# Row maxima of two attention heads searched side by side on the two 64-row halves of TensorE, in a four-layer kernel on eight cores

## The chip, the cores and the metric

The kernel is one program on one Trainium2 chip. It runs on all 8 cores, each with its own data: four batches of 1024 tokens, and two cores for a batch. The time is that of the slowest core in device microseconds (us), and the median over several executions is compared. The engines are named as the profile names them: PE is TensorE (PEld its weight loads), DVE is VectorE, ACT is ScalarE, POOL is GpSimd, SP is SyncE, which issues most DMAs.

## The reference, cut to what matters

The program computes four layers one after the other, each an attention-like part and a mixture of experts: a state-space scan, a linear attention, and two softmax attentions (layers 2 and 3). Only the last two are touched. Each has 16 heads of 8 numbers, 1024 keys, and a layer width of 128:

```python
scores = q @ k.T            # per head: 1024 queries (512 a core in layer 3) x 1024 keys, 8 numbers a head
p = softmax(scores)         # layer 3: scaled, and causal
out = p @ v                 # then the output projection, and the layer's experts (top 4 of 16; top 2 of 8)
```

## The kernel before

**Stacks.** A head has only 8 numbers, so queries and keys are split into three bf16 parts each (high, middle, low), and all nine products of a query part and a key part are stacked on the contraction: 9 blocks of 8 rows, ROWS = 72 rows. Tile `kst` holds the stacked keys and tile `qst` the stacked queries, `[75, 16 heads, columns]`. Three more rows, 72 to 74, hold ones in `kst` and in `qst` the negated row maximum of each query, in three bf16 parts. One matmul over 75 rows thus gives score minus maximum. Class `Stacks` (L2280 on) issues the DMAs that fill the tiles from two scratch tensors in DRAM, a group of GH = 4 heads at a time: `load(queue, hg)` issues 3 DMAs for the queries (L2313) and 9 for the keys (L2322).

**Search ("find").** The maxima must be known before the scores are used. So each score tile is computed twice. First the search (function `find`, L2889): `matmul(slot, qst[0:72, h, q0:q0+128], kst[0:72, h, k0:k1])` gives 128 queries x up to 512 keys in a bank of the ring; DVE takes its maximum (function `take`: L3008, or L3003 with the causal mask in layer 3) and so empties the bank. Layer 2 has 8 such tiles for a head and 32 heads (16 heads for each of two chunks of 512 queries), layer 3 has 6 for a head and 16 heads: 352 in all. After a head's last tile DVE reduces the partial maxima (L3014), POOL negates them and splits them into three parts in five small operations (L2841 to L2846), PE turns them into rows (the "turn", L2880, also in the ring), DVE copies the rows (L2997), and POOL's DMA (L2854) puts them into `qst`.

**Scores and sums.** Then, for each of 8 key blocks of 128, the four heads of a group are scored (function `scores`, L2906: 128 keys x 512 queries over 75 rows, three score banks), ACT takes the exponentials (L2959), and four matmuls with 32 columns each add probabilities times values (function `add_up`, L2925, fp32, written to four quarters of one bank). In layer 3 each score is followed by a small matmul that adds the causal mask (L2909).

**The ring.** PSUM has 8 banks: 3 of the ring, 3 for scores, one accumulator of the sums (`acc`) and one of the experts (`e_acc`). Searches, turns and the expert gates (L1859 in both layers, and the transposes and tiles of layer 3) take the ring's three banks in turn, in the order of the program. An entry must wait until the entry three places earlier is emptied: `pe.wait_ge(self.emptied, self.at[entry] - self.size + 1)`.

**The order of the work.** `attention_order` writes one list of events that PE, DVE, ACT and POOL all follow. Its list `finds` has the search tiles of head 0, 1, 2 and so on, with the turn of a head behind the fourth tile of the next. The searches up to the turn of head 3 and four tiles of head 4 come first (the lead); the others are spread over the passes, so that in a pass, which scores one group of heads in 8 groups of four scores and a sum (here called a group of the pass), the searches of the next group of heads and of the first head behind it are done. Between them stand the expert steps. Each pass waits at its scores for the maxima rows of its heads (`mrow_in`).

Of the kernel before, what the change touches and what calls it, by code (L numbers as in the profile page):

```python
# [2277 lines left out]
class Stacks:  # L2278
# [3 lines left out]

    def __init__(self, io, sb, sem, scratch, queries):
# [6 lines left out]
        self.count = (NPART + NPART * NPART) * 16  # L2290
# [13 lines left out]
    def heads(self, hg):  # L2304

        return max(hg * GH, 1), (hg + 1) * GH

    def load_queries(self, queue, hg):

        (h0, h1), queries, rows = self.heads(hg), self.queries, NPART * HD  # L2310
        src = bass.AP(self.scratch[0].tensor, h0 * queries, [[NH * queries, rows], [1, (h1 - h0) * queries]])
        for b in range(NPART):
            queue.dma_start(self.q[b * rows:(b + 1) * rows, h0:h1, :].rearrange("r h t -> r (h t)"), src  # L2313
                            ).then_inc(self.loaded[hg], 16)

    def load_keys(self, queue, hg, part):

        h0, h1 = self.heads(hg)
        src = bass.AP(self.scratch[1].tensor, (part * HD * NH + h0) * L, [[NH * L, HD], [1, (h1 - h0) * L]])
        for b in range(NPART):  # L2320
            rows = slice((part * NPART + b) * HD, (part * NPART + b + 1) * HD)
            queue.dma_start(self.k[rows, h0:h1, :].rearrange("r h t -> r (h t)"), src).then_inc(self.loaded[hg], 16)  # L2322

    def load(self, queue, hg):

        self.load_queries(queue, hg)
        for part in range(NPART):
            self.load_keys(queue, hg, part)

    def wait(self, eng, h):  # L2330
# [3 lines left out]
        elif h == 1 or h % GH == 0:  # L2334
            eng.wait_ge(self.loaded[h // GH], self.count)

    def sync_ones(self, sp):
        sp.dma_start(self.k[ROWS:ROWS + NPART, :, :], self.io["ones_rows"]).then_inc(self.ones_in, 16)
# [277 lines left out]

def attention_order(n_pass, widths, tiles, side_steps, blocks, early, late_downs, lead_slot, lead_weight, lead_start):
# [106 lines left out]
def attend(nc, io, tag, out_weights, vst, stacks, num, den, causal, router, side, scale=1.0, queries=L, accs=None, lead=LEAD_PLAIN):  # L2724
# [8 lines left out]
    MR = NPART  # L2733
# [11 lines left out]
    with stage(nc, "a" + tag) as (sb, ps, sem):  # L2745
# [17 lines left out]
        for e in order:  # L2763
            if e[0] == "find":
                entries.append(finds[e[1]])
# [20 lines left out]
        def head_of(n):  # L2786

            it, hh = divmod(n, GH)
            return it // NG, it % NG * GH + hh

        with nc.engines() as block:
# [44 lines left out]
            def _(pool):  # L2836
                def split_maxima(n):
                    hh = n % GH
                    step = Steps(pool, pool_steps, n * 4)
                    wait_apart(pool, max_ready, n + 1)  # L2840
# [8 lines left out]
                def move_maxima(n):  # L2849
# [3 lines left out]
                    rows = qst[ROWS:ROWS + MR, h, qc * CH:(qc + 1) * CH].rearrange("r (k q) -> r k q", q=P)  # L2853
# [4 lines left out]
                for e in order:  # L2858
# [4 lines left out]
                    elif e[0] == "find" and finds[e[1]][0] == "tile" and finds[e[1]][2] == tiles[-1]:  # L2863
                        split_maxima(finds[e[1]][1])
# [8 lines left out]
            def _(pe):  # L2873
                def find(i):
                    what, n, tile = entry = finds[i]
                    ring.wait_free(pe, entry)
                    slot = ring.bank(entry)
                    if what == "turn":
                        pe.wait_ge(mparts_ready, n + 1)
                        pe.transpose(slot.bitcast(BF16)[0:NPART * QC, 0:P],  # L2880
# [554 lines left out]
```

## Time and profile before

| what | value |
|---|---|
| median of 3 runs | 1109.85 us (1101.6 to 1114.35) |
| the profiled execution, whole | 1103.64 us |
| its span on the slowest core | 1101.8 us |
| spans of the 8 cores | 1094.8 to 1101.8 us |
| granted TensorE clock, mean of a core | 0.93 to 0.938 |
| PE busy | 961.2 us (87% of the span) |
| DVE busy | 680.0 us (62%) |
| ACT busy | 507.7 us (46%) |
| POOL busy | 257.3 us (23%) |

The 1.8 us between the span and the execution's own time lie outside the first and last instruction. All times of the trace are from the span's start. Layer 2's attention runs from about 588 to 871 us, layer 3's from about 909 to 1077 us. A busy PE is not PE at its peak: a matmul's time in the records runs from its start to its modelled end, and the next one starts before that. So the distance between starts says what a matmul costs where PE is full.

### The profile page before, as it was taken

The page shows a single profiled execution, that of the slowest core. Times are in us where ns is not written, and L with a number is a line of the kernel's source. Part 1 is how long each engine was busy: PE and PEld are TensorE (multiplying, and loading weights), DVE is VectorE, ACT ScalarE, POOL GpSimd, SP SyncE. Part 2 cuts the span into 40 slices and gives each one's busy share as a digit, 9 for nine tenths or more (in the row PEclk, how much of TensorE's full clock was granted, in tenths as well). Part 3 has the DMA queues.
Part 4 walks back from the last instruction along what each step waited for, and adds up shares of the span by engine and source line. Part 5 has one row for each costly group of instructions (what it writes and reads, how often), then busy time and mean ns, then how long its engine had stood idle before and what let it go on. Part 6 is the DMA issues. An engine that isn't in the chain of part 4 may idle for free.

```text
span 1101.8 us, 12533 instructions; the slowest of 8 cores (1094.8 to 1101.8 us)
## 1 busy us (share of the span) xinstructions
PE 961.2 (87%) x4017; PEld 418.6 (38%) x4017; DVE 680.0 (62%) x1234; ACT 507.7 (46%) x882; POOL 257.3 (23%) x413
## 2 busy tenths in 40 slices
PE   7887878888999999999995799999998666899971
PEld 4332222455444444444462222222222142466641
DVE  6769999685444444444446767777784375767603
ACT  4556666522335333533344356566566350244540
POOL 0036676320000000000002522233322014333211
PEclk9988999999999999999998779999999785899985
DMA  4308000003997776777326056000000156534200
GB/s 116 79 0 254 34 1 0 3 1 72 268 223 149 153 153 139 152 153 152 77 43 158 21 106 127 6 6 6 6 6 6 69 119 190 140 114 130 80 22 27
DMA packets 35634, 98.16 MB, mean 89 GB/s; under 512 B 10513, under 2 KB 19282, under 8 KB 28290
## 3 DMA queue, kind: packets, MB, share of 16 engines
q1 hardware_dynamic: 30856, 83.55, 32.5%
q0 software_dynamic: 4208, 13.01, 3.9%
q10 hardware_dynamic: 504, 0.80, 0.4%
q8 instruction: 32, 0.52, 0.2%
q14 instruction: 34, 0.28, 0.1%
HBM read 89.31 MB, written 6.29 MB: 87 GB/s over the span
## 4 chain that ended last, share of the span: by engine, by line
PE 59%; DVE 14%; issue 10%; ACT 7%; POOL 5%; DMA 3%; SPq 2%; POOLq 1%; ACTq 0%; PEld 0%; PEldq 0%; DVEq 0%
PE f_pg L1337 13%; PE f_acc L1307 13%; PE a_acc L2925 7%; PE a_ring L2889 6%; PE a_score L2906 5%; DVE ms_hs L797 3%; PE a_ring L2160 2%; ACT ms_decay L741 2%; DVE a_mx L3008 2%; PE a_e_acc L1875 1%; PE l_prod L1071 1%; ACT ms_c_sb L746 1%; PE a_ring L1859 1%; DMA e_kst<-scratch2k 1%; PE a_ring L2176 1%
## 5 line engine op out<-in xcount | busy, mean ns | idle before, releaser
L2959 ACT ACTIVATE a_prob<-a_score 128x512 f32<-128x512 f32 (+3 forms) x384 | 185.1, 547 | 122.6 <-PE a_score L2906 78.9
L3008 DVE TENSOR_REDUCE a_mx<-a_ring 128x1 f32<-128x512 f32 x288 | 186.6, 684 | 41.6 <-PE a_ring L2889 40.4
L1390 ACT ACTIVATE f_sg<-f_pg 128x512 f32<-128x512 f32 x162 | 95.2, 597 | 156.2 <-PE f_pg L1337 155.1
L1462 DVE TENSOR_TENSOR f_hid<-f_slot,f_sg 128x512 f32<-128x512 f32 x120 | 82.8, 693 | 122.4 <-PE f_acc L1307 110.5
L2889 PE MATMUL a_ring<-e_kst,e_qst 72*128 72x512 bf16 x352 | 136.5, 403 | 13.0 <-DVE a_mx L3003 3.4
L2906 PE MATMUL a_score<-e_qst,e_kst 75*128 75x512 bf16 (+3 forms) x384 | 134.9, 367 | 8.1 <-ACT a_prob L2959 4.7
L1337 PE MATMUL f_pg<-xn,early 128*128 128x512 f32 x216 | 111.6, 602 | 3.0 <-SPq L81 3.0
L1307 PE MATMUL f_acc<-f_hid,early 128*128 128x512 f32 x216 | 110.3, 592 | 0.0
L2925 PE MATMUL a_acc<-a_prob,vst 128*32 128x512 f32 (+3 forms) x768 | 95.1, 568 | 0.1
L2348 POOL MEMSET vst<- 128x2048 f32 x2 | 3.6, 1804 | 340.3 <-PEq L81 340.3
L2889 PEld LDWEIGHTS a_ring<-e_kst,e_qst 72*128 72x128 bf16 x352 | 34.8, 101 | 125.8 <-DVE a_mx L3008 68.1
L774 POOL TENSOR_TENSOR ms_hc<-ms_hs,ms_c_sb 128x1024 f32<-128x1024 f32 x31 | 73.1, 2358 | 31.8 <-DVE ms_hs L797 31.8
L690 PE MATMUL ms_p_y<-ms_hc,ident 128*128 128x512 f32 x124 | 60.4, 610 | 3.0 <-POOL ms_hc L774 2.2
L1337 PEld LDWEIGHTS f_pg<-xn,early 128*128 128x128 f32 x216 | 40.9, 191 | 56.3 <-issue 55.4
L741 ACT ACTIVATE ms_decay<-delta,a_neg 128x512 f32<-128x512 f32 x64 | 43.9, 687 | 39.0 <-DVE ms_hs L797 39.0
L1307 PEld LDWEIGHTS f_acc<-f_hid,early 128*128 128x128 f32 x216 | 41.0, 190 | 51.7 <-issue 50.5
L2906 PEld LDWEIGHTS a_score<-e_qst,e_kst 75*128 75x128 bf16 x384 | 37.9, 100 | 51.2 <-ACT a_prob L2959 21.5
L1337 PE MATMUL f_pg<-xn,f_late 128*128 128x512 f32 x108 | 55.1, 592 | 0.0
L1462 DVE TENSOR_TENSOR f_hid<-r_slot,f_sg 128x512 f32<-128x512 f32 x40 | 27.1, 691 | 45.0 <-PE f_acc L1307 30.2
L1307 PE MATMUL f_acc<-f_hid,f_late 128*128 128x512 f32 x108 | 54.3, 592 | 0.0
L2854 POOL DMA_DIRECT2D e_qst<-a_mrow x48 | 29.5, 616 | 96.4 <-DVE a_mrow L2997 96.4
L1892 ACT ACTIVATE e_th<-a_ring 128x512 f32<-128x512 f32 x25 | 14.9, 597 | 69.2 <-PE a_ring L1859 35.3
(430 smaller groups left out, 1432.3 us busy)
## 6 DMA issues: line engine op xcount, KB each, us to landing
f_slot<-table SPq DMA_DIRECT2D x60, 512.0 KB, 7.1
r_slot<-table SPq DMA_DIRECT2D x20, 512.0 KB, 7.1
early<-in_e_w SPq DMA_DIRECT2D x6, 1152.0 KB, 16.4
wide<-table SPq DMA_DIRECT2D x48, 128.0 KB, 5.5
f_late<-in_e_w SPq DMA_DIRECT2D x3, 1152.0 KB, 22.4
e_qst<-scratch2q SPq DMA_DIRECT2D x9, 192.0 KB
e_kst<-scratch2k SPq DMA_DIRECT2D x27, 64.0 KB
e_kst<-scratch3k SPq DMA_DIRECT2D x27, 64.0 KB
```

The lines of the kernel that those rows point to most:

```text
L690: mm = pe.matmul(cut(p_y, c), ident[:, :], cut(hc[:, m % BUF, :], c), start=(m % NS == 0), stop=False, skip_group_check=True)
L741: act.activation(cut(decay, c), at(delta, h * L + c * CH, CH), ACT.Exp, scale=a_neg[:, h, n:n + 1]).then_inc(decay_ready, 1)
L774: pool.tensor_tensor(hc[:, m % BUF, :], hs[:, m % BUF, :], c_sb[:, m % 2, :], ALU.mult).then_inc(hc_ready, 1)
L1307: pe.matmul(acc[:, c, :], weight(r, 1), hid[:, k % BUF, :], start=(r == 0), stop=(r == NB - 1)).then_inc(down_mm, 1)
L1337: pe.matmul(pg[:, k % GATES, :], weight(r, 0), cut(xn, c), start=True, stop=True).then_inc(gate_mm, 1)
L1390: act.activation(sg[:, k % BUF, :], pg[:, k % GATES, :], ACT.Silu).then_inc(sg_ready, 1)
L1462: dve.tensor_tensor(hid[:, k % BUF, :], experts.slot(n)[:, r % QUAD, :], sg[:, k % BUF, :], ALU.mult).then_inc(hid_ready, 1)
L2889: mm = pe.matmul(slot[:, 0:k1 - k0], qst[0:ROWS, h, q0:q0 + P], kst[0:ROWS, h, k0:k1], start=True, stop=True)
L2906: mm = pe.matmul(slot[:, 0:CH - lo], kst[:, h, g * P:(g + 1) * P], qst[:, h, qc * CH + lo:(qc + 1) * CH], start=True, stop=True)
L2925: mm = pe.matmul(acc[32 * hh:32 * hh + 32, lo:CH], vst[:, g, h0 + hh, :], prob[:, g % 2, hh, lo:CH], start=(g == 0), stop=(g == KT - 1), s ...
L2959: act.activation(prob[:, g % 2, hh, lows[g]:CH], score[:, n % NSC, 0:CH - lows[g]], ACT.Exp, scale=scale).then_inc(prob_ready, 1)
L3008: dve.tensor_reduce(mx[:, hh, qt, half:half + 1], slot[:, 0:k1 - k0], AX.X, ALU.max).then_inc(ring.emptied, 1)
```

## The change

From the second group of heads of each chunk on, heads n and n + 2 of a group are searched together. The stacks of heads 2 and 3 of such a group ("upper" heads) no longer stand at row 0 but at row 64: eight of the nine blocks (all but that of the two low parts) at rows 64 to 127, the ninth at rows 0 to 7, the three maxima rows at 8 to 10, and zeros in rows 11 to 63. The search of a pair is two matmuls, one over rows 0 to 63 for the lower head and one over rows 64 to 127 for the upper, each with 8 of the 9 blocks; both banks of the ring must be free before the first is issued. The scores of a lower head go over 75 rows as before, those of an upper head over all 128. Heads of the first group (0 to 3, and 16 to 19 in layer 2) are searched one at a time over 72 rows as before.

`finds` has the pairs one behind the other, (4,6), (5,7), (8,10) and so on; both turns of a pair stand behind the second tile of the next. A group's stacks are loaded with more and smaller DMAs (7 for queries, 18 for keys, 2 for the zero rows), and the ones rows with 8 in place of 1. In the code of the change `place` maps a head to its place in the new order, for the semaphores.

```diff
-        self.k = sb("kst", [ROWS + NPART, NH, L], BF16)
-        self.q = sb("qst", [ROWS + NPART, NH, queries], BF16)
+        self.k = sb("kst", [P, NH, L], BF16)
+        self.q = sb("qst", [P, NH, queries], BF16)
...
+    def upper(self, h):
+        return h >= GH and h % GH >= GH // 2
+
+    def row(self, block, upper):
+
+        if not upper:
+            return block * HD
+        return self.HALF + block * HD if block < self.BLOCKS - 1 else 0
...
+        for upper in self.halves(hg):
+            h0, h1 = self.heads(hg, upper)
+            src = bass.AP(self.scratch[1].tensor, (part * HD * NH + h0) * L, [[NH * L, HD], [1, (h1 - h0) * L]])
+            for b in range(NPART):
+                row = self.row(part * NPART + b, upper)
+                queue.dma_start(self.k[row:row + HD, h0:h1, :].rearrange("r h t -> r (h t)"), src
+                                ).then_inc(self.loaded[hg], 16)
...
+        if hg:
+            h0, h1 = self.heads(hg, True)
+            for t in (self.k, self.q):
+                queue.dma_start(t[HD + NPART:self.HALF, h0:h1, :], self.io["zero_rows"][:, :, 0:t.shape[2]]
+                                ).then_inc(self.loaded[hg], 16)
...
+def pair_of(n):
+
+    return (n,) if n // GH % (NH // GH) == 0 else (n, n + GH // 2)
+
+
+def searched(heads):
+
+    return [n for n in range(heads) if len(pair_of(n)) == 1 or n % GH < GH // 2]
...
-    for n in range(heads):
+    turns = []
+    for n in searched(heads):
+        together = pair_of(n)
         for i, tile in enumerate(tiles):
-            if n > 0 and i == min(lead_slot, len(tiles) - 1):
-                finds.append(("turn", n - 1, None))
-            finds.append(("tile", n, tile))
-        ends.append(len(finds))
-    finds += [None] * LAST_PAUSE + [("turn", heads - 1, None)]
+            if i == min(lead_slot // len(together), len(tiles) - 1):
+                finds += turns
+            finds.append(("tile", together, tile))
+        turns = [("turn", m, None) for m in together]
+        ends += [len(finds)] * len(together)
+    finds += [None] * LAST_PAUSE + turns
...
+                def find(together, tile):
                     qt, half, k0, k1 = tile
-                    qc, h = head_of(n)
...
+                    for n in together:
+                        ring.wait_free(pe, ("tile", n, tile))
+                    for n in together:
+                        qc, h = head_of(n)
+                        if tile == tiles[0] and qc == 0 and n == together[0]:
+                            stacks.wait(pe, h)
+                        rows = slice(0, ROWS)
+                        if len(together) > 1:
+                            rows = slice(P // 2, P) if stacks.upper(h) else slice(0, P // 2)
+                        q0 = qc * CH + qt * P
+                        pe.matmul(ring.bank(("tile", n, tile))[:, 0:k1 - k0], qst[rows, h, q0:q0 + P], kst[rows, h, k0:k1],
+                                  start=True, stop=True).then_inc(ring.filled, 1)
...
+                    rows = stacks.rows(h)
+                    mm = pe.matmul(slot[:, 0:CH - lo], kst[0:rows, h, g * P:(g + 1) * P],
+                                   qst[0:rows, h, qc * CH + lo:(qc + 1) * CH],
                                    start=True, stop=True)
...
+    o["zero_rows"] = np.zeros((P // 2 - HD - NPART, GH // 2, L), bf)
```

The first place is PE in layer 2's passes. In the kernel before, two groups of a pass stand so (`a2_ring<-e2_kst,e2_qst` is a search, `a2_score` a score, `a2_acc` a sum, `a2_ring<-identb,a2_mparts` a turn):

```order
L2889 MATMUL a2_ring<-e2_kst,e2_qst 128x512
L2880 MATMUL a2_ring<-identb,a2_mparts 12x128
L2906 MATMUL a2_score<-e2_qst,e2_kst 128x512
L2889 MATMUL a2_ring<-e2_kst,e2_qst 128x512
L2906 MATMUL a2_score<-e2_qst,e2_kst 128x512
L2889 MATMUL a2_ring<-e2_kst,e2_qst 128x512
L2906 MATMUL a2_score<-e2_qst,e2_kst 128x512
L2889 MATMUL a2_ring<-e2_kst,e2_qst 128x512
L2906 MATMUL a2_score<-e2_qst,e2_kst 128x512
L2925 MATMUL a2_acc<-a2_prob,vst2 32x512 x4
```

In the changed kernel, at a like place of a pass, L2961 is the search, L2978 the score, L2998 the sum:

```order
L2961 MATMUL a2_ring<-e2_kst,e2_qst 128x512 x2
L2978 MATMUL a2_score<-e2_qst,e2_kst 128x512
L2961 MATMUL a2_ring<-e2_kst,e2_qst 128x512 x2
L2978 MATMUL a2_score<-e2_qst,e2_kst 128x512 x2
L2961 MATMUL a2_ring<-e2_kst,e2_qst 128x512 x2
L2978 MATMUL a2_score<-e2_qst,e2_kst 128x512
L2998 MATMUL a2_acc<-a2_prob,vst2 32x512 x4
```

Searches and scores stood one and one; now three pairs stand in this group with one or two scores between them, and other groups have two pairs or none. A group without pairs holds the two turns of a pair instead:

```order
L2978 MATMUL a2_score<-e2_qst,e2_kst 128x512
L2945 MATMUL a2_ring<-identb,a2_mparts 12x128
L2978 MATMUL a2_score<-e2_qst,e2_kst 128x512
L2945 MATMUL a2_ring<-identb,a2_mparts 12x128
L2978 MATMUL a2_score<-e2_qst,e2_kst 128x512 x2
L2998 MATMUL a2_acc<-a2_prob,vst2 32x512 x4
```

The second place is SP, the queue that loads the stacks of the second group of heads of layer 3 and then the token rows of the experts. Before:

```order
L2313 DMA e_qst<-scratch3q 24x2048 x3
L2322 DMA e_kst<-scratch3k 8x4096 x9
L2029 DMA wide<-slots3x 128x5x128 [waits e0_r_max_ready]
```

And in the changed kernel:

```order
L2344 DMA e_qst<-scratch3q 24x1024 x5
L2344 DMA e_qst<-scratch3q 16x1024
L2344 DMA e_qst<-scratch3q 8x1024
L2354 DMA e_kst<-scratch3k 8x2048 x18
L2365 DMA e_kst<-in_zero_rows 53x2048
L2365 DMA e_qst<-in_zero_rows 53x2x512
L2029 DMA wide<-slots3x 128x5x128 [waits e0_r_max_ready]
```

12 DMAs ahead of the rows have become 27.

## Rows read from the trace of the kernel before

**Rows 1.** Busy time by stretch: layer 2 from 628, layer 3 from 905 us.

```profile
core 5: us, PE busy (x) PEld busy (x) DVE busy (x) ACT busy (x) POOL busy (x), PEclk, DMA share, GB/s
628.00:664.00 36.00, 35.92 (x137) 9.17 (x137) 25.69 (x49) 19.50 (x35) 7.17 (x27) 0.70 0.47 96
740.00:780.00 40.00, 38.86 (x193) 11.29 (x192) 31.77 (x60) 24.65 (x48) 12.35 (x37) 1.00 0.02 5
1005.00:1037.00 32.00, 31.88 (x285) 21.41 (x284) 24.36 (x71) 16.55 (x43) 11.05 (x29) 1.00 0.42 135
```

**Rows 2.** Timeline of PE and DVE, 729 to 740: start us, us, engine line op.

```profile
729.51 1.07 PE L2925 MATMUL a_acc<-a_prob,vst 128*32 128x512 f32 x8
...
732.05 0.38 PE L2906 MATMUL a_score<-e_qst,e_kst 75*128 75x512 bf16 x1
...
732.36 1.06 PE L2925 MATMUL a_acc<-a_prob,vst 128*32 128x512 f32 x8
...
738.27 0.39 PE L2889 MATMUL a_ring<-e_kst,e_qst 72*128 72x512 bf16 x1
...
738.70 0.69 DVE L3008 TENSOR_REDUCE a_mx<-a_ring 128x1 f32<-128x512 f32 x1 [0.52 <-PE a_ring L2889]
738.71 0.38 PE L2889 MATMUL a_ring<-e_kst,e_qst 72*128 72x512 bf16 x1
...
739.44 0.10 PEld L2889 LDWEIGHTS a_ring<-e_kst,e_qst 72*128 72x128 bf16 x1 [0.19 <-DVE a_mx L3008]
```

**Rows 3.** Timeline, end of layer 2's lead, 624 to 626: searches with nothing between.

```profile
624.04 0.10 PEld L2889 LDWEIGHTS a_ring<-e_kst,e_qst 72*128 72x128 bf16 x1 [0.84 <-DVE a_mx L3008]
624.64 0.10 PEld L2889 LDWEIGHTS a_ring<-e_kst,e_qst 72*128 72x128 bf16 x1 [0.49 <-DVE a_mx L3008]
```

**Rows 4.** Timeline of PE in layer 1, 240 to 243; l_prod alternates rows 0 to 63, 64 to 127.

```profile
240.59 1.99 PE L1071 MATMUL l_prod<-l_q_one,l_k 64*128 64x512 f32 x8
242.50 0.71 PE L1081 MATMUL l_rest<-ident,l_k 128*128 128x128 f32 x4
```

**Rows 5.** Chain of waits: twelve fp32 matmuls of 512 columns in one row, layer 1's experts.

```profile
556.07 5.15 PE f_acc L1307 x12
```

**Rows 6.** Groups of instructions by line, layer 3, 905 to 1072 us.

```profile
L3003 DVE CUSTOM_DVE_ANT_0 a_ring<-a_ring,e_d_hide 128x256 f32<-128x256 f32 x64 | 35.5, 565 | 2.1 <-PE a_ring L2889 1.9
L3003 DVE DVE_READ_ACCUMULATOR2_ANT a_mx<- 128x1 f32 x64 | 9.1, 142 | 0.0
```

**Rows 7.** Groups by line, layer 2, 628 to 870 us: what PE itself waited for.

```profile
L2906 PE MATMUL a_score<-e_qst,e_kst 75*128 75x512 bf16 x256 | 98.8, 397 | 4.5 <-ACT a_prob L2959 2.9 <-DMA e_qst<-a_mrow 1.6
L2889 PE MATMUL a_ring<-e_kst,e_qst 72*128 72x512 bf16 x220 | 88.0, 404 | 1.8 <-DVE pw_trig L1913 0.7 <-DVE e_sg L1906 0.4 <-DVE e_prod L1913 0.4
L1875 PE MATMUL a_e_acc<-e_hid,e_w 128*128 128x512 f32 x32 | 17.5, 627 | 5.3 <-POOL e_hid L1932 5.3
```

**Rows 8.** Timeline, layer 2's first pass: sums at 1.2 GHz.

```profile
635.46 1.94 PE L2925 MATMUL a_acc<-a_prob,vst 128*32 128x512 f32 x8
...
641.28 1.94 PE L2925 MATMUL a_acc<-a_prob,vst 128*32 128x512 f32 x8
...
649.67 0.38 PE L2889 MATMUL a_ring<-e_kst,e_qst 72*128 72x512 bf16 x1
```

**Rows 9.** SP's queue of DMA issues, start us, us for all of a row.

```profile
631.86 4.80 SPq L2322 DMA_DIRECT2D e_kst<-scratch2k  x9
...
662.34 1.22 SPq L2313 DMA_DIRECT2D e_qst<-scratch2q  x3
663.61 4.13 SPq L2322 DMA_DIRECT2D e_kst<-scratch2k  x9
...
913.46 1.71 SPq L2313 DMA_DIRECT2D e_qst<-scratch3q  x3
915.21 4.12 SPq L2322 DMA_DIRECT2D e_kst<-scratch3k  x9
927.62 2.27 SPq L2029 DMA_DIRECT2D wide<-slots3x  x3
```

More of the change, by code:

```diff
@@ L2289, in __init__, with maxima, rows @@
         self.ones_in = sem("ones_in")
-        self.count = (NPART + NPART * NPART) * 16
+    def upper(self, h):
[4 more added lines that the diff above has]
+        return self.HALF + block * HD if block < self.BLOCKS - 1 else 0
+    def maxima(self, h):
+        first = HD if self.upper(h) else ROWS
+        return slice(first, first + NPART)
+    def rows(self, h):
+        return P if self.upper(h) else ROWS + NPART
     def first_queries(self, queue):
@@ L2316, in load_keys, with heads @@
-    def load_keys(self, queue, hg, part):
[L2318 to L2322, printed above, removed]
+    def heads(self, hg, upper):
+        if hg == 0:
+            return 1, GH
+        first = hg * GH + upper * GH // 2
+        return first, first + GH // 2
@@ new lines, in halves @@
+    def halves(self, hg):
+        return (False, True) if hg else (False,)
+    def load_queries(self, queue, hg):
+        queries = self.queries
+        for upper in self.halves(hg):
+            h0, h1 = self.heads(hg, upper)
+            for b in range(NPART):
+                runs = [(0, NPART)] if b < NPART - 1 or not upper else [(0, NPART - 1), (NPART - 1, NPART)]
+                for p0, p1 in runs:
+                    src = bass.AP(self.scratch[0].tensor, (p0 * HD * NH + h0) * queries,
+                                  [[NH * queries, (p1 - p0) * HD], [1, (h1 - h0) * queries]])
+                    row = self.row(b * NPART + p0, upper)
+                    queue.dma_start(self.q[row:row + (p1 - p0) * HD, h0:h1, :].rearrange("r h t -> r (h t)"), src
+                                    ).then_inc(self.loaded[hg], 16)
@@ L2764, in attend @@
             if e[0] == "find":
-                entries.append(finds[e[1]])
+                what, n, tile = finds[e[1]]
+                entries += [("tile", m, tile) for m in n] if what == "tile" else [finds[e[1]]]
             elif e[0] == "gate":
@@ L2789, in head_of, with search_ends @@
             return it // NG, it % NG * GH + hh
+        place = {n: i for i, n in enumerate(m for n in searched(NPASS * GH) for m in pair_of(n))}
+        def search_ends(e):
+            if e[0] == "find" and finds[e[1]][0] == "tile" and finds[e[1]][2] == tiles[-1]:
+                return finds[e[1]][1]
+            return ()
         with nc.engines() as block:
@@ L2862, in _ @@
                         side.gpsimd_fetch(pool)
-                    elif e[0] == "find" and finds[e[1]][0] == "tile" and finds[e[1]][2] == tiles[-1]:
-                        split_maxima(finds[e[1]][1])
+                    elif search_ends(e):
+                        for n in search_ends(e):
+                            split_maxima(n)
                     elif e[0] == "find" and finds[e[1]][0] == "turn":
@@ L2988, in _, with take @@
             def _(dve):
-                def take(i):
-                    what, n, tile = entry = finds[i]
+                def take(what, n, tile):
+                    entry = (what, n, tile)
                     hh = n % GH
@@ L3000, in take @@
                     if tile == tiles[0] and n >= GH:
[L3001 removed]
+                        dve.wait_ge(max_ready, place[n - GH] + 1)
                     if causal and k0 <= qt * STEP < k1:
@@ L3038, in _ @@
                 for e in order:
-                    if e[0] == "find":
-                        take(e[1])
+                    if e[0] == "find" and finds[e[1]][0] == "turn":
+                        take(*finds[e[1]])
+                    elif e[0] == "find":
+                        for n in finds[e[1]][1]:
+                            take("tile", n, finds[e[1]][2])
                     elif e[0] == "pair" and e[1] < FIRST_PAIRS:
```

64 lines of the change are left out of this document (29 added, 35 removed).

## The prediction

> **What bounds the kernel now.** I read the stretches first. In layer 2's passes PE is busy for 38.86 of 40 us and DVE for 31.77, ACT for 24.65; late in layer 3 PE for 31.88 of 32 [rows 1]. The clock is at its full level there (2.4 GHz) and at 0.70 on average in the first pass. Next the timeline, for the distance between starts. In a pass a search at 738.27 and the next at 738.71 with a score between them make 0.22 us for one stream of 512 columns [rows 2]. A group with four searches, four scores and a sum takes 732.36 - 729.51 = 2.85 us; less eight streams of 0.22 that leaves 1.09 for the sum and what surrounds it. So PE is full, and DVE, with 0.60 us for a search (starts in the lead, where nothing stands between searches: 624.04, 624.64 [rows 3]), needs 2.4 of the 2.85. It is the second bound, close behind. Last the groups of instructions: PE itself waited little in 628 to 870 us, 5.3 for POOL's `e_hid`, 4.5 at scores, 1.8 at searches [rows 7]. The searches' banks were free in time because searches and scores alternate: one search every 0.44 us in a burst of four, over three banks, and the sum's 1.09 us lets DVE catch up.
>
> **Part 1, streams saved.** Do two matmuls on the two halves of the rows run together? Layer 1 has the very pattern: eight fp32 records of 512 columns and 64 rows, alternating between the halves, start at 240.59 and the next work at 242.50 [rows 4]. One such record costs (5.15 - 0.16) / 12 = 0.42 to 0.43 in a row [rows 5], with 0.16 taken off for the tail of the last, a matmul's 0.38 less its stream [rows 2], eight would be 3.4. They took 1.91. So the halves overlap fully: four steps of 0.43 are 1.72, and 0.19 remain. A pair of searches therefore costs one stream. Layer 2 has 96 pairs: 96 x 0.22 = 21.1 us. Layer 3 has 36, of which in each six four have 512 columns and two 256: 6 x 5 x 0.22 = 6.6. Together -27.7. In the first pass a stream costs twice as much until 649 us (two sums are 5.82 apart there, 0.38 for a matmul comes back at 649.67 [rows 8]); about 14 pairs fall there, another 14 x 0.21 = -3.
>
> **Part 2, switches added.** PE now alternates between the whole array (scores, experts), the two halves (pairs) and 32 columns (sums, turns). What does a switch cost? From the score at 732.05 to the sum at 732.36 are 0.31, a stream is 0.22: 0.09 [rows 2]. Into the halves and out again, layer 1 shows the 0.19 above [rows 4]. I take 0.10 a switch. The bounds are 0 (if the halves cost nothing in bf16, and 0.19 was fp32 weight loading) and 0.20 (if weights are also exposed at each). Counted in the order of both programs, the switches go from 192 to 348 in layer 2 and from 86 to 153 in layer 3: 223 more, +22.3 (0 to 45). Twenty times an fp32 matmul follows a pair directly, and its weights, until now loaded under the search, are exposed, at most the 0.19 again; 20 x 0.1 = +2.
>
> By the Trainium skill (TensorEngine Tiling (Array Packing), section Key Properties) a change of the tiling mode drains TensorE, a change of the tile within it does not. The trace agrees for whole array to 32 columns with its 0.09; that the same holds for the halves in bf16 no row shows.
>
> **Part 3, waits for banks.** This decides the sign. A pair needs two banks of three, so it waits until DVE has finished the first tile of the pair before. From a search's start to DVE's start are 738.70 - 738.27 = 0.43, DVE takes 0.69, and PE's weight load comes 0.05 behind its end (739.44) [rows 2]: 1.17, and as DVE needs 2 x 0.60 for a pair, 1.2 us from pair to pair. What PE has to do in between is less: with one score between two pairs 0.22 + 0.10 + 0.22 + 0.10 = 0.64, a wait of 0.56; with two scores 0.86, a wait of 0.34. Across a sum there is none. In layer 2's order I count 26 gaps with one score (five of them at half clock, where the wait is about 0.3), 23 with two (two at half clock, none there), 2 with nothing (1.0 each) and 4 with an expert gate, whose ACT and DVE steps hold a bank (about 0.4 each): 21 x 0.56 + 5 x 0.3 + 21 x 0.34 + 2 + 1.6 = 24 us. In layer 3 a masked tile takes DVE 0.565 + 0.142 = 0.71 [rows 6], but most gaps hold the mask's matmuls and the experts' tiles; a dozen short gaps at about 0.4 make 5. Together +29. Lower bound: 10, if half of it falls where PE would wait for something else and DVE is quicker than in [rows 3]; upper 35.
>
> By the Trainium skill (the same page, section PSUM Bottleneck) tiling speeds up TensorE but not the evacuation of PSUM, which may become the bottleneck; the 0.60 in [rows 3] agrees. By that rule alone the 27.7 would be mostly lost; without it the sum would be 29 lower.
>
> **Part 4, what the longer passes hide.** PE's present waits of 5.3 + 4.5 + 1.8 [rows 7] stand partly where it will now wait for banks or come later anyway: half of 11.6, -6 (0 to -11).
>
> **Part 5, no cost expected.** Scores over 128 rows stream as many columns as over 75: 0, since time goes by columns in every row above. A group's load grows from 12 DMAs to 27. At 0.53 an issue (4.80 for 9) that is 14 us in place of 6 [rows 9]. In layer 3 the first such load stands ahead of the experts' rows: 913.46 + 27 x 0.46 = 926, before the 927.62 at which these go out for another reason; hidden, with 1.5 us of cover, and up to 3 if it is gone. In layer 2 the fourth group's load starts at 662.34 and will land near 679. The pair (12,14) is now searched in the second half of the second pass, near 680: 0 to 4, I take 0. Queued behind it on SP are the second half of `wide` and the stores of the sums, used much later. The turns stand two pairs behind a head's end in place of four tiles, about as long; POOL splits both heads one after the other. The 7 more DMAs for ones stand in a queue that then waits for projections: 0.
>
> **Sum.** -27.7 - 3 + 22.3 + 2 + 29 - 6 = +16.6 us. A check by groups of a steady pass: three pairs take 2 x 1.2 + 0.22 + 0.10 + 0.22 + 1.09 = 4.0; two pairs 1.2 + 0.22 + 0.10 + 0.44 + 1.09 = 3.05; a turn group about 2.45. Of eight groups four, two and two are such: 27.0, against 8 x 2.85 and four turns of 0.25 before, 23.8. So 16 pairs cost 3.2 more, or 0.2 each; 132 pairs 26 before parts 4 and the cold stretch. The profiled execution took 1103.64, so 1120. The median shown is 6.2 higher; on it, 1109.85 + 16.6 = 1126.
>
> **Rivals.**
> A. The waits are mostly hidden (bound of 10 in part 3): -27.7 - 3 + 22.3 + 2 + 10 - 6 = -2, 1108: no change. For it: DVE has 20% of its time free. Against it: the order puts three pairs in one group and none in another, which no average helps.
> B. Faster. Whole array and halves change without a drain. Place: the 223 borders between a pair and work on the whole array. Price: part 2 is 0. The bank waits would take most of that where they bind; with them at their low bound the sum is -27.7 - 3 + 2 + 10 - 3 = -22, 1088. It decides if a score starts 0.22 behind the second search of a pair. Against it: 0.19 in [rows 4].
> C. PE's gaps keep the clock at its lower level longer. At half clock a group takes 5.8 in place of 2.85 [rows 8]; six more such groups are +18: 1144. For it: 0.70 in the first pass [rows 1], where PE was busy throughout; against it: it rose during that pass although groups stood as later.
> D. The change does not do what it says: in bf16 the two matmuls of a pair run one after the other. Then -30.7 is gone and the waits shrink by 0.22 in 47 gaps: +37, 1147. Against it: [rows 4].
>
> **How the numbers follow.** The forecast 0.55, A 0.20, B 0.07, C 0.11, D 0.07. The forecast's own range is 1117 to 1136 (a switch of 0.08 to 0.13, waits 22 to 35). The range 1107 to 1143 takes in A and stops short of B, D and the end of C. Slower by over 1% (11 us; about what a measurement can tell from no change) holds most of the forecast, C and D: 0.52 + 0.11 + 0.07 = 0.70. Within 1%: A and the forecast's low end, 0.22. Faster: B, 0.08.
>
> **What would show it.** Right: the two searches of a pair start within 0.01 us, DVE's maxima run back to back in groups with three pairs, the weight load of a pair's first search waits for `a_mx` with about 0.5 us, and layer 2's passes of 30 us become about 33. A distance of 0.31 from pair to score shows the switch, 0.22 refutes it. Wrong would be: pairs starting 0.64 apart where one score stands between them (no bank wait), passes no longer than before, or new waits for DMAs of `kst` ahead of pairs, which part 5 puts at nothing.

## The result and the profile after

The changed kernel takes 1182.33 us (median of 10 runs, 1172.91 to 1248.73), the kernel before 1105.42 (10 runs), and the ratio is 1.0639 with a 95% interval of 1.059 to 1.0687: some 70 us slower. The forecast was 1126, with a range up to 1143, so the direction was right and the size was not. Some medians, here and below, hold executions in which the clock of one die was disturbed; the ratios leave those out, and where there is no ratio I give the undisturbed executions. The profiled execution took 1171.6 us.

The page of it, in the same order as a reader would take it: engines, slices, chain.

```profile
span 1169.8 us, 12763 instructions; the slowest of 8 cores (1154.0 to 1169.8 us)
PE 971.8 (83%) x4017; PEld 408.6 (35%) x4017; DVE 683.5 (58%) x1234; ACT 511.7 (44%) x882; POOL 255.7 (22%) x413
PEclk9998999999999999999986597997899885789995
PE 50%; DVE 14%; issue 9%; DMA 8%; SPq 7%; ACT 6%; POOL 4%; POOLq 1%; ACTq 0%; PEld 0%; PEldq 0%; DVEq 0%
...
L2961 PE MATMUL a_ring<-e_kst,e_qst 64*128 64x512 bf16 (+1 forms) x352 | 90.3, 422 | 70.3 <-DMA e_qst<-in_zero_rows 29.5
```

PE's busy time is no lower than before, 971.8 us, though 132 streams are gone, and its searches (L2961) now stand idle for 70.3 us. The largest releaser named is a transfer that part 5 of the prediction costed at nothing: the zero rows.

**The zero rows.** The chain of waits, layers 2 and 3; then what PE itself waited for in layer 2 (588 to 928 us), the answer to [rows 7].

```profile
644.21 21.77 DMA e_qst<-in_zero_rows
685.59 23.51 DMA e_qst<-in_zero_rows
...
1015.65 21.95 DMA e_qst<-in_zero_rows
```

```profile
PE a_ring L2961 <- DVE a_mx L3083: 26.7, 56, 1.3
...
PE a_ring L2961 <- DMA e_qst<-in_zero_rows: 19.4, 2, 12.1
...
PE a_e_acc L1875 <- POOL e_hid L1932: 6.9, 5, 2.7
```

The two loads of a group, keys and queries, land 22 to 24 us after the issue of the second. In layer 2 PE stands for 19.4 us in two waits, in layer 3 for another 10.1. The view of the DMA engines from 687 to 693 us, when nothing but this load is under way for most of the time, tells why.

```profile
DMA  0600000000000000000000000000000000000003
GB/s 1 27 0 7 0 0 0 0 0 0 0 27 27 27 27 27 27 27 27 27 27 27 27 27 27 27 27 27 0 27 27 27 27 27 27 27 27 27 27 150
DMA packets 54, 0.14 MB, mean 23 GB/s; under 512 B 15, under 2 KB 16, under 8 KB 54
## 3 DMA queue, kind: packets, MB, share of 16 engines
q1 hardware_dynamic: 38, 0.14, 6.9%
```

Queue q1 takes 6.9% of sixteen engines' time, which is one engine (6.25%), and moves 27 GB/s; the slices with other traffic reach 150. Both loads together are 424 KB, at 27 GB/s 16 us; that the rest of the 22 is other traffic on the same engine is likely, but not shown. By the Trainium skill (DMA: Bandwidth & Descriptors, section Why a DMA increments its semaphore by 16 and not by 1) a DMA from SP runs on as many engines as the largest number up to 16 that divides the outermost dimension of both its sides, here the rows; 53 is prime, so on one. The trace agrees, with its 6.9%. The row of DMA shares reads 0 wherever this load runs alone: a mean over sixteen engines hides one that is full.

SP's queue shows the same from the side of the issues, the answer to [rows 9].

```profile
643.82 0.34 SPq L2365 DMA_DIRECT2D e_kst<-in_zero_rows  x1
644.21 0.46 SPq L2365 DMA_DIRECT2D e_qst<-in_zero_rows  x1
644.76 18.13 SPq L1591 DMA_DIRECT2D wide<-table  x16
...
985.72 0.73 SPq L2365 DMA_DIRECT2D e_qst<-in_zero_rows  x1
986.45 14.87 SPq L2029 DMA_DIRECT2D wide<-slots3x  x3
```

Three issues for `wide` took 2.27 us in [rows 9] and take 14.87 behind the zero rows. The 16 of layer 2 take 18.13; in the kernel before they took 9.86:

```profile
636.76 9.86 SPq L1591 DMA_DIRECT2D wide<-table  x16
```

The issues queued behind the load are held up too.

**The pairs.** Timeline of PE and DVE in a steady pass, the answer to [rows 2].

```profile
782.76 0.39 PE L2961 MATMUL a_ring<-e_kst,e_qst 64*128 64x512 bf16 x2 [0.82 <-DVE a_mx L3083]
...
783.08 0.39 PE L2978 MATMUL a_score<-e_qst,e_kst 128*128 128x512 bf16 x1
...
785.21 0.39 PE L2961 MATMUL a_ring<-e_kst,e_qst 64*128 64x512 bf16 x2
785.63 2.54 DVE L3083 TENSOR_REDUCE a_mx<-a_ring 128x1 f32<-128x512 f32 x4 [1.06 <-PE a_ring L2961]
...
786.47 0.39 PE L2961 MATMUL a_ring<-e_kst,e_qst 64*128 64x512 bf16 x2 [0.87 <-DVE a_mx L3083]
...
791.65 0.39 PE L2961 MATMUL a_ring<-e_kst,e_qst 64*128 64x512 bf16 x2 [0.67 <-DVE a_mx L3083]
...
791.98 0.39 PE L2978 MATMUL a_score<-e_qst,e_kst 128*128 128x512 bf16 x1
...
792.90 0.61 PE L2961 MATMUL a_ring<-e_kst,e_qst 64*128 64x512 bf16 x2 [0.53 <-DVE a_mx L3083]
793.45 0.61 PE L2978 MATMUL a_score<-e_qst,e_kst 128*128 128x512 bf16 x1
```

Two searches stand in one row of 0.39 us (x2, 0.39): they run together. From pair to score it is 783.08 - 782.76 = 0.32: one stream and a switch of 0.10. From pair to pair it is 1.26 us with nothing between (785.21, 786.47) and 1.25 with one score (791.65, 792.90), in that case with a wait of 0.53; the forecast was 1.2 and 0.56. DVE takes four maxima in 2.54 us back to back. All this is as predicted. Not predicted is what the last two rows show: the same matmuls take 0.61 from 792.9 on. The clock has fallen to 1.2 GHz, in the middle of layer 2, over 80 us after the last wait for a DMA.

**The clock.** Busy time by stretch. The kernel before had 0.70 in the first pass [rows 1] and 1.00 in every stretch from 664 to 860 us.

```profile
630.00:644.00 14.00, 12.42 (x37) 2.35 (x36) 10.37 (x20) 6.03 (x11) 2.54 (x11) 0.50 0.32 82
644.00:667.00 23.00, 15.13 (x50) 2.49 (x50) 9.21 (x18) 6.18 (x11) 3.09 (x12) 0.50 0.38 109
...
690.00:712.00 22.00, 9.85 (x44) 2.48 (x40) 8.36 (x15) 4.96 (x10) 3.15 (x11) 0.74 0.40 117
...
780.00:820.00 40.00, 33.31 (x143) 7.55 (x135) 27.15 (x49) 18.15 (x33) 10.29 (x31) 0.83 0.02 4
820.00:860.00 40.00, 35.03 (x159) 9.18 (x158) 26.74 (x56) 21.36 (x39) 9.15 (x27) 0.91 0.02 4
```

Over the whole of layer 2's attention the granted clock is 0.85 against 0.93 before (first line: the kernel before):

```profile
583.00:871.00 288.00, 256.63 (x1160) 74.90 (x1160) 197.19 (x399) 161.55 (x301) 85.85 (x220) 0.93 0.19 39
583.00:929.00 346.00, 269.92 (x1160) 70.63 (x1160) 200.90 (x404) 165.42 (x302) 84.80 (x220) 0.85 0.14 36
```

With two levels, 0.5 and 1, a mean of 0.85 over 346 us is 2 x 0.15 x 346 = 104 us at the lower one; in the kernel before, 0.93 over 288 us, it is 40. From the store of the scratch to the store of the sums, read from the chain of both, layer 2 grew from 288.0 us to 345.1 (583.08 to 928.20); from the store of its scratch to the fetch of the experts' rows, layer 3 grew from 173.5 to 184.9. So 57 of the 69 us lie in layer 2, and the experiments are read there first.

### The profile page after: what moved, and what is told of

It is laid out like the page before. It is cut to its first block, busy times and chain, and to the rows that moved or that the text cites. A ratio compares the mean times of both kernels' runs of the same rounds, so it can differ in the third digit from the quotient of the medians.

```text
span 1169.8 us, 12763 instructions; the slowest of 8 cores (1154.0 to 1169.8 us)
## 1 busy us (share of the span) xinstructions
PE 971.8 (83%) x4017; PEld 408.6 (35%) x4017; DVE 683.5 (58%) x1234; ACT 511.7 (44%) x882; POOL 255.7 (22%) x413
## 4 chain that ended last, share of the span: by engine, by line
PE 50%; DVE 14%; issue 9%; DMA 8%; SPq 7%; ACT 6%; POOL 4%; POOLq 1%; ACTq 0%; PEld 0%; PEldq 0%; DVEq 0%
PE f_pg L1337 12%; PE f_acc L1307 12%; DMA e_qst<-in_zero_rows 6%; PE a_acc L2998 5%; PE a_score L2978 4%; DVE a_mx L3083 3%; PE a_ring L2961 3%; SPq L2354 3%; DVE ms_hs L797 3%; ACT ms_decay L741 2%; PE a_e_acc L1875 1%; PE a_ring L2160 1%; PE l_prod L1071 1%; SPq L2029 1%; ACT ms_c_sb L746 1%
## 5 line engine op out<-in xcount | busy, mean ns | idle before, releaser
L3034 ACT ACTIVATE a_prob<-a_score 128x512 f32<-128x512 f32 (+3 forms) x384 | 189.1, 546 | 194.0 <-PE a_score L2978 124.4
L2961 PE MATMUL a_ring<-e_kst,e_qst 64*128 64x512 bf16 (+1 forms) x352 | 90.3, 422 | 70.3 <-DMA e_qst<-in_zero_rows 29.5
L2978 PE MATMUL a_score<-e_qst,e_kst 75*128 75x512 bf16 (+6 forms) x384 | 133.2, 388 | 5.8 <-ACT a_prob L3034 5.5
L2998 PE MATMUL a_acc<-a_prob,vst 128*32 128x512 f32 (+3 forms) x768 | 102.5, 609 | 0.1
L2961 PEld LDWEIGHTS a_ring<-e_kst,e_qst 64*128 64x128 bf16 (+1 forms) x352 | 24.0, 97 | 167.1 <-DVE a_mx L3083 82.7
L774 POOL TENSOR_TENSOR ms_hc<-ms_hs,ms_c_sb 128x1024 f32<-128x1024 f32 x31 | 73.0, 2357 | 31.9 <-DVE ms_hs L797 31.9
L2978 PEld LDWEIGHTS a_score<-e_qst,e_kst 75*128 75x128 bf16 (+1 forms) x384 | 34.8, 100 | 85.2 <-ACT a_prob L3034 42.7
L2920 POOL DMA_DIRECT2D e_qst<-a_mrow x48 | 28.8, 601 | 102.4 <-DVE a_mrow L3072 101.1
L2907 POOL TENSOR_SCALAR a_neg<-a_mxf 128x4 f32<-128x4 f32 x48 | 10.6, 220 | 174.6 <-DVE a_mxf L3089 174.4
```

The lines of the kernel that those rows point to most:

```text
L774: pool.tensor_tensor(hc[:, m % BUF, :], hs[:, m % BUF, :], c_sb[:, m % 2, :], ALU.mult).then_inc(hc_ready, 1)
L2961: pe.matmul(ring.bank(("tile", n, tile))[:, 0:k1 - k0], qst[rows, h, q0:q0 + P], kst[rows, h, k0:k1], start=True, stop=True).then_inc(ring ...
L2978: mm = pe.matmul(slot[:, 0:CH - lo], kst[0:rows, h, g * P:(g + 1) * P], qst[0:rows, h, qc * CH + lo:(qc + 1) * CH], start=True, stop=True)
L2998: mm = pe.matmul(acc[32 * hh:32 * hh + 32, lo:CH], vst[:, g, h0 + hh, :], prob[:, g % 2, hh, lo:CH], start=(g == 0), stop=(g == KT - 1), s ...
L3034: act.activation(prob[:, g % 2, hh, lows[g]:CH], score[:, n % NSC, 0:CH - lows[g]], ACT.Exp, scale=scale).then_inc(prob_ready, 1)
```

## The experiments

Three theories stood after the result. Z: the load of zero rows. W: waits for banks of the maxima, as in part 3, but dearer. S: switches, and what they do besides their 0.10 us.

**Zero rows in two loads.** The changed kernel with 48 rows and 5 rows:

```diff
-            for t in (self.k, self.q):
-                queue.dma_start(t[HD + NPART:self.HALF, h0:h1, :], ...)
+            first = HD + NPART
+            for r0, r1 in ((first, first + 48), (first + 48, self.HALF)):
+                for t in (self.k, self.q):
+                    queue.dma_start(t[r0:r1, h0:h1, :], ...)
```

> The changed kernel, each load of 53 zero rows cut into one of 48 and one of 5 rows. Theory 1: one DMA of 53 rows is carried out row after row (106 packets of 4 KB in a row for keys and queries, 22 us), and PE waits for it twice in layer 2 and twice in layer 3 (29.5 us of wait in the profile after) and loses its clock by it; 48 rows are spread over the DMA engines, so both go: 1128 us, with 1120 to 1138 allowed, about 17 to 25 above the kernel before. Theory 2: most of the loss is the pairs' own (bank waits, and a clock that these gaps keep low); then at most the 29.5 us come back and it stays above 1145.

Measured: 1145.74 us, ratio 1.035 (1.0308 to 1.0393). No wait for zero rows is left in the list of waits, and SP's 16 issues for `wide` take 9.87 us again:

```profile
648.78 0.37 SPq L2367 DMA_DIRECT2D e_qst<-in_zero_rows  x1
649.25 9.87 SPq L1591 DMA_DIRECT2D wide<-table  x16
```

The ratio falls by 0.029, some 32 us; layer 2 takes 324.1 us in place of 345.1. But 39 us over before remain where theory 1 had some 23 (1128), and the time lies in the range of theory 2: there is a second cause of about the same size.

**Zero rows in the kernel before.** To see Z alone, the same loads go into rows 75 to 127 of the kernel before, and the searches wait for them:

```diff
+        if hg:
+            h0, h1 = hg * GH + GH // 2, (hg + 1) * GH
+            for t in (self.k, self.q):
+                queue.dma_start(t[ROWS + NPART:P, h0:h1, :], ...).then_inc(self.loaded[hg], 16)
```

> The kernel before, with the changed kernel's loads of 53 zero rows added (into rows 75 to 127 of its stacks, where nothing reads them) and counted in the wait for a group's stacks. Searches are single and in the order of before. Theory 1: each such pair of loads lands 22 us after its issue, and the third and fourth group's searches of layer 2 begin near that time: 3 to 20 us slower than before. Theory 2: less than 3 us.

Measured: 1138.83 us, ratio 1.0293 (1.0251 to 1.0336), 32 us, above the range that I gave. PE waits for it in layer 2 as in the changed kernel:

```profile
PE a_ring L2894 <- DMA e_qst<-in_zero_rows: 14.3, 2, 8.2
```

Layer 2 grew by 23 us (585.66 to 896.74), more than these 14.3: the clock over it is 0.89, not 0.93. So here the waiting cost twice, once as it stands and once by the lower clock.

**The same, cut.** Rows or bytes?

> The kernel before with the same zero rows as in before_zero_rows (rows 75 to 127 of the last two heads of each group, 53 rows of keys and of queries), but each load cut into 48 rows and 5 rows; nothing of the computation is left out. Theory: what before_zero_rows paid (+33 us) was that a load of 53 rows is worked off by one DMA engine; 48 rows are spread over the engines, so this costs nothing: 1100 to 1112. Rival: it is the number of bytes that the loads add at that place; then cutting changes little: 1125 to 1140.

Measured: 1107.56 and 1110.66 us, beside a median of 1107.28 for the kernel before on that chip. Two executions are too few for a ratio; but nothing like 32 us is left, and layer 2 takes 285.0 us in the profiled one. The bytes are the same, so it is the number of rows in one load that costs. Theory Z is settled: about 32 of the 70 us.

**The layout without pairs.** All of the change's stacks, loads and scores over 128 rows, but each head is searched alone over the whole array and in the order of before (zero rows as 48 and the rest):

```diff
-    return (n,) if n // GH % (NH // GH) == 0 else (n, n + GH // 2)
+    return (n,)
...
-                            rows = slice(P // 2, P) if stacks.upper(h) else slice(0, P // 2)
+                        rows = slice(0, P if stacks.upper(h) else ROWS)
```

> The changed kernel's stacks, loads and scores (upper heads at row 64, scores of these over 128 rows, 29 DMAs a group, zero rows cut 48 and the rest), but every head is searched alone in the order of before, over the whole array (72 rows, or all 128 for an upper head). Theory (the layout itself costs nothing once the zero rows are spread): 1105 to 1111 us. Rival (the many small loads hold SP or PE, or 128 rows stream slower): 1115 or more.

Measured: 1101.42 us (10 runs), ratio 0.9981 (0.996 to 1.0003), a little below the range expected. The 29 DMAs of a group, the longer queue on SP and the scores of 128 rows cost nothing. Part 5 was right in these.

**Halves without pairs.** Single searches on 64 rows from head 4 on (which leaves eight of nine blocks, as the change does), so that each has a switch before and behind it and no stream is saved; 418 switches more than before:

```diff
-                        if len(together) > 1:
+                        if h >= GH:
```

> As layout_only, but from head 4 on each single search goes over 64 rows: rows 0 to 63 for a lower head, 64 to 127 for an upper, 8 of 9 blocks each. Nothing overlaps, since a score stands between, so the switches alone are measured: 418 more than before. At 0.10 us each +42: 1147, with 1135 to 1155 allowed. Rival (a switch between whole array and halves is free): within 5 us of layout_only.

Measured: 1150.42 and 1149.66 us, 48 more than the layout alone, as expected with 418 x 0.10 = 42. But the trace shows that this agreement is partly luck. Timeline of PE at full clock: searches of 64 rows, then of 72.

```profile
742.01 0.39 PE L2980 MATMUL a_score<-e_qst,e_kst 75*128 75x512 bf16 x1
742.33 0.39 PE L2963 MATMUL a_ring<-e_kst,e_qst 64*128 64x512 bf16 x1
742.65 0.39 PE L2980 MATMUL a_score<-e_qst,e_kst 128*128 128x512 bf16 x1
...
745.59 0.38 PE L2963 MATMUL a_ring<-e_kst,e_qst 72*128 72x512 bf16 x1
745.81 0.38 PE L2980 MATMUL a_score<-e_qst,e_kst 128*128 128x512 bf16 x1
```

0.32 from start to start with a switch, 0.22 without: the price of 0.10 holds in bf16. At the lower clock it is about the same: 660.64 - 660.10 = 0.54 here, 635.41 - 634.99 = 0.42 in the layout alone. The stretches of this kernel, 628 to 700 and 700 to 820 us, say the rest:

```profile
628.00:700.00 72.00, 72.00 (x187) 12.64 (x186) 35.92 (x63) 28.41 (x48) 11.33 (x38) 0.51 0.56 103
700.00:820.00 120.00, 118.20 (x523) 32.98 (x522) 86.41 (x158) 72.46 (x127) 33.55 (x98) 1.00 0.03 7
```

PE has no gap in 72 us and its clock stays at the lower level; the layout alone has 0.84 in the same stretch. Layer 2's mean is 0.86 over 331 us, 93 us at half clock against 34 in the layout alone, which at a full PE is about 29 us. So in layer 2 clock and switches both cost, in layer 3, where the clock is the same in both (0.85), PE's busy time grew by 10 us. How the 48 divide exactly is not to be had from this run: 42 and 29 are together more than 48, and some of it is absorbed by waits that both kernels have.

**A search waits for its own bank alone.** In the change both banks are waited for ahead of the first search of a pair. Here (on the version with 48 and 5 rows):

```diff
                     for n in together:
                         ring.wait_free(pe, ("tile", n, tile))
-                    for n in together:
                         qc, h = head_of(n)
```

> As z48, but each search of a pair waits for its own bank only, so the first may run while the second's bank is still being read. If the wait for VectorE's first tile of the pair before is what costs, PE is blocked one instruction later and nothing is gained: within 4 us of z48. If the cost is that VectorE runs dry between pairs, it falls by 8 us or more.

Measured: 1140.47 us, ratio 1.03 (1.0249 to 1.0351), 5 us less, between the two expectations. PE's waits of matmuls for maxima in layer 2 fall from 25.1 us to 7.2:

```profile
PE a_ring L2962 <- DVE a_mx L3084: 7.2, 19, 1.3
```

18 us of waits were taken away and 5 came back. The rest moved: the timeline has pairs whose second search starts 0.6 us behind the first, by itself, so that it costs a stream of its own; PE's busy time in layer 2 rises from 268.7 to 280.8 us.

```profile
775.55 0.39 PE L2962 MATMUL a_ring<-e_kst,e_qst 64*128 64x512 bf16 x1
776.14 0.39 PE L2962 MATMUL a_ring<-e_kst,e_qst 64*128 64x512 bf16 x1 [0.21 <-DVE a_mx L3084]
```

So the recorded wait was no price here: behind it stood what comes next anyway, DVE's 1.2 us for a pair.

**An even spread.** A pair counts as two places when the searches are spread over the groups, so that three pairs seldom share a group:

```diff
             finds.append(("tile", together, tile))
+            finds += [None] * (len(together) - 1)
```

> As z48, but a pair counts as two tiles where the searches are spread over a pass, so that fewer groups have three pairs and none has only turns. Bank-wait theory: waits fall where two scores now stand between pairs, 3 to 8 us faster than z48. If gaps between pairs do not matter: the same as z48 within 3 us.

Measured: 1129.81 us, ratio 1.0209 (1.0162 to 1.0257), 16 us less, twice what I expected. PE's waits for maxima are no shorter, 25.5 us:

```profile
PE a_ring L2964 <- DVE a_mx L3086: 25.5, 53, 1.3
```

The clock is better: in layer 2 0.90 over 307.9 us (62 us at half clock) for 0.87 over 324.1 (84), at most 11 of the 16 us; in the median of the eight cores, where 71 us at half clock become 54, at most 8. And a wait that is not for a bank has all but gone, that of the experts' product for POOL's `e_hid` (first line: the version with 48 and 5 rows; second: with the even spread):

```profile
PE a_e_acc L1875 <- POOL e_hid L1932: 6.1, 5, 2.7
PE a_e_acc L1875 <- POOL e_hid L1932: 1.2, 2, 0.6
```

These 5 us and the clock make up most of the 16, read from the traces alone; no run separates them. The bank waits, by which I had expected the gain, stayed.

**Both together.**

> The changed kernel with zero rows cut into 48 and 5, with each search waiting for its own bank and with a pair counted as two places in the spread over the groups. Theory: the two edits take away different waits (the first of two searches waiting for the second bank; three pairs in one group), so their gains add: 1145.7 - 5 - 16 = 1125 (1120 to 1128), still slower than before. Rival: both take away the same waits in crowded groups; then it is that of the spread alone, 1128 to 1132.

Measured: 1123.81 us, ratio 1.0154 (1.0094 to 1.0213). The two edits add, and the best version with pairs that was run at full work is still 17 us slower than no pairs.

**DVE's work cut to a quarter.** The strongest test of W: the unmasked maxima read a quarter of their columns, in the version with 48 and 5 rows and, as its control, in the kernel before.

```diff
-dve.tensor_reduce(mx[:, hh, qt, half:half + 1], slot[:, 0:k1 - k0], AX.X,
+dve.tensor_reduce(mx[:, hh, qt, half:half + 1], slot[:, 0:(k1 - k0) // 4], AX.X,
```

> z48 with VectorE's unmasked maxima taken over the first quarter of each tile's columns; the other three quarters are left out of the maximum. So a tile's bank comes free after about 0.2 us in place of 0.60, in layer 2 throughout. If bank waits and the clock that is lost by them are what remains of the 40 us in z48, it falls by 25 us or more, to 1120 or less. If the switches are, it stays above 1132.

> The kernel before with the same cut of the maxima. PE is full there and banks are free in time: 0 to 5 us faster than before (the waits of 1.8 us at searches and some of POOL's chain). If VectorE were a second bound in it, 10 us or more.

Measured: 1110.14 us with pairs, ratio 1.0036 (1.0013 to 1.0059), and 1101.76 for the control, 0.9955 (0.9932 to 0.9977). Taking most of DVE's work away gives back 1.035 - 1.0036, about 35 us, with pairs, and 5 us without; so DVE's share in the cost of the pairs is 30 us. Layer 2 takes 292.9 us in place of 324.1, with 1.4 us of PE's waits for maxima.

What is left, (1.0036 - 0.9955) x 1105 = 9 us, is what pairs cost when banks are free. Layer 2 of both, first with pairs, then the control:

```profile
584.01:876.86 292.85, 254.61 (x1160) 69.32 (x1160) 102.90 (x403) 162.41 (x302) 84.63 (x220) 0.91 0.18 43
586.25:872.19 285.94, 257.15 (x1160) 77.54 (x1160) 109.89 (x403) 161.51 (x302) 85.85 (x220) 0.91 0.17 39
```

The clock is the same, 0.91, and PE is busy for 2.5 us less: the streams saved do pay for the switches. What makes the layer 6.9 us longer is that PE stands idle for 38.2 us in place of 28.8, and hardly at maxima (1.4 and 0.9): it waits 7.1 us for POOL's `e_hid` (2.9 in the control), 8.4 for POOL's parts ahead of the turns (7.3), 2.0 for `e_sg` (0.4) and 1.4 for loads of stacks (0.7).

**Four banks.** A remedy that keeps the full work: four banks for maxima, two for scores, beside its control.

```diff
-    RING, NSC = 3, 3
+    RING, NSC = 4, 2
```

> As z48_even_own, but the ring of maxima has four banks and the scores two in place of three and three (the experts' gate products use the scores' two banks in turn). Theory: a pair now waits for banks of the pair before last, so what is left of bank waits goes; against its control before_ring4 it is 5 us slower to 10 us faster. Rival: DVE needs 1.2 us a pair whatever the banks are, and the waits only shift: 15 to 25 slower than the control.

> The kernel before with four banks for the maxima and two for the scores in place of three and three: the control of even_own_ring4. Two score banks make PE wait for ScalarE's exponentials: 1110 to 1135. Should the score banks not bind, it is the kernel before, 1105.

Measured: 1123.73 us, ratio 1.0146 (1.0079 to 1.0214), against 1118.69 for the control, 1.0105 (1.002 to 1.019). Pairs cost 5 us over the control, but the intervals are wide enough to allow none or some 15; so the rival's 15 to 25 is unlikely, not excluded. Beside z48_even_own nothing is gained: two banks for scores cost what the fourth bank saves. No version with pairs was faster than the kernel before.

## Why the prediction was wrong

The forecast was +16.6 us, and the change cost 70. Some 32 of the 54 us between them are the zero rows, which part 5 put at nothing. The other 22 are there in the version with 48 and 5 rows too, and the traces divide them. Medians of the eight cores, from the store of a layer's scratch to its last sum:

| us | layer 2: length | PE busy | PE idle | at half clock | layer 3: length | PE busy | PE idle |
|---|---|---|---|---|---|---|---|
| before | 282.4 | 256.6 | 25.8 | 40 | 178.0 | 146.1 | 31.9 |
| 48 and 5 rows | 316.7 | 262.6 | 54.1 | 71 | 183.2 | 145.7 | 37.5 |
| before, maxima quartered | 279.0 | 255.8 | 23.2 | 44 | 175.8 | 144.7 | 31.1 |
| 48 and 5 rows, maxima quartered | 285.4 | 249.5 | 35.9 | 39 | 179.6 | 145.2 | 34.4 |

The two layers grew by 39.5 us: PE is busy for 5.6 us more and idle for 33.9 more. Of the idle time 28 are new waits for maxima (27.0 in layer 2 and 8.6 in layer 3, mean of the cores; 2.6 and 4.8 before), 6 are others. By the steps of the prediction:

- **Part 1, streams saved, and part 2, switches: right.** Two searches stand in one row of 0.39; a switch costs 0.10 (0.32 from pair to score, and 0.32 against 0.22 in halves_single). Together they forecast that PE is busy for 6.4 us less (-27.7 - 3 + 22.3 + 2). With the maxima quartered, where the clock is that of the control, it is 5.8 less.
- **A term for the clock: missing.** At full work of DVE the busy time grows by 5.6 us in place of falling by 6.4. This is 12 us, and layer 2 has 31 us more at half clock, worth up to 15. (Some 4 of the 12 can be the ends of the matmuls ahead of the 55 waits: a record of 0.39 us counts as busy in full where nothing follows at 0.32.) The step that failed is the one from a wait to its price: it kept the clock of the kernel before, the lower level only until 649 us, and did not ask what the clock does in a stretch with gaps. With the maxima quartered the 31 us are gone, so it is the waits on DVE that bring them, not the switches by themselves.
- **Part 3, waits for banks: right as waits.** Forecast 29 us, found 28; in the changed kernel a wait of 0.48 us, 56 times in layer 2 (26.7 us). That the quartered maxima give back 30 us net is no second proof of the 29: of the 31 us that layer 2 loses, 13 are PE's busy time and 18 its idle time, so the price is a mixture of waits and clock, and that it comes near the forecast of waits alone is luck. By the Trainium skill (TensorEngine Tiling (Array Packing), section PSUM Bottleneck) tiling makes TensorE faster and not the emptying of PSUM; z48_quarter_max agrees, with these 30 us given back once the emptying is short.
- **Part 4, -6 for what longer passes hide: wrong in sign.** PE's other waits grew by 6 us, a miss of 12. In the changed kernel those for `e_hid` are 6.9 us (5.3 before [rows 7]); those at scores fell only from 4.5 to 3.4. With the maxima quartered, too, it is PE's idle time by which pairs lose: 16 us more in both layers, against 5.8 less of busy time.
- **Part 5, no cost expected: failed in one of its items.** I priced a load by its issue (0.46 each, 27 of them) and put its landing "near 679", as if every load landed like those in the profile. The zero rows, the one shape that was new, got no price of their own. They cost 32 us, by two routes (z48 against the change, and before_zero_rows against before), which agree. The waits that the prediction named as what "would be wrong", for DMAs ahead of pairs, are what the profile shows. The items beside it, more DMAs and scores over 128 rows, cost nothing (layout_only).
- **The check by groups of a steady pass** used the same waits, at full clock, so it was no second source.
- **Rivals.** C had a part of the mechanism, a clock that stays low, but I set it in place of the forecast, where it comes with it, for the waits of the forecast bring it. Its argument against, that the clock had risen in a pass with the same groups, did not look at what the change does to the groups. A fell (waits are not hidden), B fell (0.32, not 0.22), D fell (pairs overlap).

In one line: 70 = about 32 for 53 rows on one DMA engine, about 30 (35 less the control's 5) for waits on DVE with their clock, and about 9 for other waits of PE, less what the streams save beyond the switches. The three add up by the way they are taken, as differences of one row of ratios. What supports them from outside is that before_zero_rows gives 32 as well, with no pairs in it.

What stays open: when switches keep the clock low. Some 156 more in layer 2 did not, with quartered maxima (39 us at half clock, 44 in the control); some 300 more, in halves_single, did (80 against 36 in the layout alone, medians of the cores). And why pairs lengthen PE's waits for POOL and for the experts' steps was not tested.

## What to carry to other kernels

Price each new transfer by its landing and its own shape, above all by how many DMA engines its rows divide over: 48 rows and 5 cost nothing here where 53 in one load cost 32 us. When matmuls are paired to save a stream, count the banks first (a pair needs two free at once) and each border with other work at 0.10 us; where DVE empties a bank in 0.60 us and PE fills two in 0.22, the pair waits. And where a change puts gaps into a full PE, read the clock: here the waits cost their own time and slower work besides. A recorded wait is still no price: 18 us of them taken away (z48_own_bank) gave back 5.

## What was not expected of the hardware

- A load of 53 rows is worked off by one DMA engine at 27 GB/s and holds up the issues behind it in SP's queue (three issues 14.87 us in place of 2.27).
- The clock can stay near 1.2 GHz while PE shows no gap: 0.51 over 72 us, busy 72.00, when searches on 64 rows and scores over the whole array alternate; with searches over the whole array the same work had 0.84.
- The clock fell late in layer 2 of the changed kernel, at 792.9 us, in a run of pairs with waits of 0.4 to 0.9 us between them, where in the kernel before it was at its full level.
- A switch costs about the same at both levels: at half clock starts are 0.54 us apart in halves_single and 0.42 to 0.43 in layout_only, at full clock 0.32 and 0.22.
